# Zeroing the adjacency table in 16 transfers ahead of the first loads and 12 among them, and placing message pieces two by two

**Trace summary.** One profiled execution on the slowest core, in us unless ns is written; L12 is line 12 of the kernel. 1 busy time (PEld: TensorE's weight loads), 2 busy tenths in 40 slices (PEclk: granted clock), 3 DMA queues, 4 the chain that ended last, 5 costly groups with the idle time before them and its releaser, 6 DMA issues.

```text
span 9206.0 us, 200051 instructions
## 1 busy us (share of the span) xinstructions
PE 8256.4 (90%) x68152; PEld 5959.0 (65%) x68152; DVE 6367.2 (69%) x13575; ACT 3680.1 (40%) x10806; POOL 5262.3 (57%) x4703
## 2 busy tenths in 40 slices
PE   1499999999986799899659999999999998999998
PEld 1366666666633679488547777766777776777776
DVE  2488889999953221322235555559999998999998
ACT  5245444444431000200015555554555554555554
POOL 0588878878872000000017777727777776877775
PEclk9999999999975789799669999989999998999998
DMA  8733333333306778487663333322222222222221
GB/s 303 250 92 100 103 118 103 105 105 104 103 15 244 290 273 322 159 304 291 257 256 83 83 83 83 83 64 56 53 54 54 53 54 44 54 53 54 53 54 38
DMA packets 894188, 1162.35 MB, mean 126 GB/s; under 512 B 238584, under 2 KB 782746, under 8 KB 893230
## 3 DMA queue, kind: packets, MB, share of 16 engines
q1 hardware_dynamic: 699724, 1078.21, 34.8%
q0 software_dynamic: 150336, 28.94, 3.9%
q10 hardware_dynamic: 43426, 45.70, 1.6%
HBM read 1018.20 MB, written 133.22 MB: 125 GB/s over the span
## 4 chain that ended last, share of the span: by engine, by line
PE 55%; DVE 22%; issue 7%; DMA 5%; POOL 5%; SPq 4%; ACT 1%; DVEq 0%; ACTq 0%
PE ps L865 17%; PE ps L944 10%; PE ps L745 8%; DVE msg L2081 5%; DMA arena<-adj 5%; POOL arena L691 5%; PE ps L734 4%; DVE arena L2074 4%; PE ps L823 4%; DVE dinv L2074 4%; PE ps L882 3%; SPq L606 3%; DVE invdeg L1516 2%; DVE dinv L1516 2%; PE ps L830 2%
## 5 line engine op out<-in xcount | busy, mean ns | idle before, releaser
L691 POOL DMA_INDIRECT arena<-tab,x_all x3030 | 3247.0, 1072 | 3077.5 <-DMA tab<-stage 2136.8
L709 POOL DMA_INDIRECT adj<-acc x1616 | 1961.7, 1214 | 558.5 <-issue 470.0
L944 PE MATMUL ps<-arena 128*128 128x192 bf16 (+1 forms) x16464 | 1169.3, 234 | 191.5 <-DMA arena<-adj 190.6
L944 PEld LDWEIGHTS ps<-arena 128*128 128x128 bf16 x16464 | 1119.6, 103 | 248.8 <-DMA arena<-adj 218.6
L1138 ACT ACTIVATE wide<-ps,not_all 128x256 bf16<-128x256 f32 x1616 | 741.0, 484 | 1196.8 <-PE ps L830 1196.8
L745 PE MATMUL ps<-dinv,acc 128*128 128x384 bf16 x5454 | 991.7, 339 | 46.2 <-DVE acc L1548 45.7
L1310 ACT ACTIVATE arena<-w_iota,rel 128x128 f32<-128x128 f32 x3232 | 988.7, 388 | 13.1
L745 PE MATMUL ps<-invdeg,acc 128*128 128x384 bf16 x5454 | 987.4, 338 | 2.8 <-issue 2.8
L745 PEld LDWEIGHTS ps<-dinv,acc 128*128 128x128 bf16 x5454 | 544.9, 104 | 442.9 <-issue 149.5
L745 PEld LDWEIGHTS ps<-invdeg,acc 128*128 128x128 bf16 x5454 | 543.5, 104 | 394.9 <-issue 99.6
L1687 DVE TENSOR_TENSOR arena<-hot_a,threes 128x1024 bf16<-128x1024 bf16 x606 | 738.5, 1219 | 0.0
(11 more groups left out here) (334 smaller groups left out, 13508.4 us busy)
## 6 DMA issues: line engine op xcount, KB each, us to landing
arena<-adj SPq DMA_DIRECT2D x588, 896.0 KB, 6.8
x_all<-src_parts SPq DMA_DIRECT2D x606, 192.0 KB
arena<-rels SPq DMA_DIRECT2D x202, 512.0 KB
arena<-tab SPq DMA_DIRECT2D x1616, 64.0 KB
adj<-zero SPq DMA_DIRECT2D x28, 3136.0 KB, 28.0
arena<-rT SPq DMA_DIRECT2D x404, 128.0 KB
arena<-tab,x_all POOLq DMA_INDIRECT x3030
adj<-acc POOLq DMA_INDIRECT x1616
```

Source lines behind the costliest of these rows:

```text
L691: pool.indirect_dma_start(G[b][:, u, :], None, TABLE[PHASES[p]], bass.IndirectOffsetOnAxis(ap=idx[:, t:t + 1], axis=0)).then_inc(gathered[ ...
L709: pool.indirect_dma_start(adj_cells, bass.IndirectOffsetOnAxis(ap=pair[:, t, 0:1], axis=0), pair16[:, t, 2:3], None).then_inc(celled[g], 16)
L944: last = mm(ps[:, 2 * par + u // 2, u % 2 * W:(u % 2 + 1) * W], ring[i][:, s, u * P:(u + 1) * P], rows[:, j * SC + s, :, :].rearrange("p k ...
```

**Old kernel.**

| | before |
|---|---|
| measured, median of 3 | 9203.67 us |
| profiled execution, its own time / its span | 9207.99 / 9206.0 us |
| busy: PE, DVE, ACT, POOL | 90%, 69%, 40%, 57% |
| first and last start of a scatter (POOL L709) | 368.3 and 2824.5 us |
| scatters: busy, mean | 1961.7 us, 1214 ns |
| placing (DVE L1687), 606 of them | 738.5 us, 1219 ns each |
| last store of node rows: issued; stores take | 212.41 us; 8.2 to 8.3 us to landing |
| zeroing transfers (SPq L606), issue to landing | median 28.0 us |

**Task.**

```
# 0: tensor-product messages over edges, summed by node
m   = silu(einsum('ei,ej,ijh->eh', x[col], edge_attr_8, W_msg_tp) * c) @ W_msg_lin * c2
agg = segment_sum(m, row, num_segments=6250)
x   = layernorm(x + (x + silu(einsum('ni,nh,ihk->nk', x, agg, W_upd_tp) * c3) @ W_upd_lin * c2))
# 1: six GCN layers (enc 3, dec 3), each:
#    agg = segment_sum(h[src] * dinv[src] * dinv[dst], dst) + h * dinv**2 + b
x   = layernorm(x + tanh(h6))
# 2: segment_max(x[src] * edge_weight, dst) @ W.T + b
# 3: twice: w = relu(edge_attr_13 @ f1 + b) @ f2 + b; messages, segment_sum, GRU cell
```

**Modification.**

`ZEROS_LATE` goes from 4 to 12. 16 zeroing transfers stay ahead of the first loads, one follows the third batch, and 11 follow every second batch of the first six turns, which are unrolled for this. The GpSimd program still waits for all 28 before its first scatter. `hot_a`, the one-hot of the low source bits, holds each value twice side by side, and `place` multiplies over pairs, so that both inputs and the output have pairs of neighbouring bf16 values innermost. The results are the same values in the same places. `NG` is 14, so `NG - 4` is the 10 it was.

```diff
-        hot_a = sb("hot_a", [P, HT, A8], bf16)
+        hot_a = sb("hot_a", [P, HT, A8, 2], bf16)
...
-        ZEROS_LATE = 4
+        ZEROS_LATE = 12
+        ZERO_TURNS = 6
...
             edge_loads0(0, range(3))
-            zero_table(ZEROS - ZEROS_LATE, ZEROS)
-            edge_loads0(0, range(3, SL))
-            with sp.Fori(1, FULL) as it:
+            zeroed = ZEROS - ZEROS_LATE + 1
+            zero_table(zeroed - 1, zeroed)
+            for turn in range(ZERO_TURNS):
+                for b in range(SL):
+                    if turn > 0 or b >= 3:
+                        edge_loads0(turn, [b])
+                        if b % 2 == 1:
+                            zero_table(zeroed, zeroed + 1)
+                            zeroed += 1
+            assert zeroed == ZEROS
+            with sp.Fori(ZERO_TURNS, FULL) as it:
                 edge_loads0(it, range(SL))
...
-                if G == 10:
+                if G == NG - 4:
...
             def place(h, i):
-                tt(placed[h][:, i, :, :, :], hot_a[:, :, :].unsqueeze(3).to_broadcast([P, HT, A8, 16]),
-                   threes[h][:, :, i, :].unsqueeze(2).to_broadcast([P, HT, A8, 16]), ALU.mult).then_inc(v.sem, 1)
+                tt(placed[h][:, i, :, :, :].rearrange("p u a (f c) -> p u a f c", c=2),
+                   hot_a[:, :, :, :].unsqueeze(3).to_broadcast([P, HT, A8, 8, 2]),
+                   threes[h][:, :, i, :].rearrange("p u (f c) -> p u f c", c=2).unsqueeze(2)
+                   .to_broadcast([P, HT, A8, 8, 2]), ALU.mult).then_inc(v.sem, 1)
...
-                tt(hot_a[:, :, :], w["iota"][:, 0:A8].unsqueeze(1).to_broadcast([P, HT, A8]),
-                   src_a[:, ds(k * HT, HT)].unsqueeze(2).to_broadcast([P, HT, A8]), ALU.is_equal).then_inc(v.sem, 1)
+                tt(hot_a[:, :, :, :], w["iota"][:, 0:A8].unsqueeze(1).unsqueeze(3).to_broadcast([P, HT, A8, 2]),
+                   src_a[:, ds(k * HT, HT)].unsqueeze(2).unsqueeze(3).to_broadcast([P, HT, A8, 2]), ALU.is_equal
+                   ).then_inc(v.sem, 1)
```

More of the change, by code:

```diff
@@ L1494, in place_ends @@
                     ts(sevens, w["iota"][:, 1:GR], float(GR), None, ALU.mult).then_inc(ends_placed, 1)
-                elif G == 11:
+                elif G == NG - 3:
                     placed_by(3)
@@ L1498, in place_ends @@
                     nc.vector.tensor_copy(block_f, block_i).then_inc(ends_placed, 1)
-                elif G == 12:
+                elif G == NG - 2:
                     placed_by(5)
@@ L1503, in place_ends @@
                     ts(block_112, block_f, float(PK), None, ALU.mult).then_inc(ends_placed, 1)
-                elif G == 13:
+                elif G == NG - 1:
                     placed_by(7)
```

**Effect.** The kernel now needs 1.3% less time.

The changed kernel takes 9087.79 us (median of 6, 9082.64 to 9089.94) against 9204.25 us for the kernel before (median of 6). The ratio is 0.9873 with a 95% interval of 0.9861 to 0.9886: 116 us faster. The profiled execution took 9089.21 us, its span is 9087.4 us.

The account below looks back on a forecast made before the run. Two chains bound the kernel: the TensorE-paced message pass, started by SyncE's loads, and GpSimd's scatters, expected to stay ahead of the block loads. 75 us from the earlier start less 5 for queued loads gave 9134 us, range 9112 to 9195.

Parts of the forecast that it names:

- loads queued behind late ones: Message pass: loads queued behind late zeroing transfers were allowed 5 us against the 75 us gained.
- cheaper placing alone gives the pass nothing: Message pass: TensorE paces it at 10.83 us a batch; VectorE's three placings of 1.22 us fit under that.
- The earlier start: SyncE ahead of the pass: first loads go out some 8 zeroing transfers, 75 us, earlier; pass and node stage follow.
- The scatters: GpSimd's 1616 scatters: start near 530 us, about 1.37 us each in the pass, end at 2729, ahead of block loads at 2767.
- The forecast's other side: Placing keeps 1.22 us or scatters 1.54 us: block loads start near 2934 us, about 9295 us; chance of slower 0.14.
- The placing's own length: VectorE's placing, with pairs side by side, was expected to take some 0.65 us in place of 1.22.

**Why the prediction was right on the direction and wrong on the size.**

The prediction was a gain of 70 us, as 75 us from fewer zeroing transfers ahead of the first loads less 5 for loads queued behind late ones, with a time of at least 9112 us. Measured is a gain of 116 us, 9088 us. Two things in it failed: the claim that cheaper placing alone gives the pass nothing, and a stall of 21 us that its sum left out. The main cause of the gain is that the message pass ends 117 us earlier (2476 in place of 2593 us), and the node stage and the block loads follow it by the same amount. In the pass, 72 us come from its earlier start, 21 us from a stall that is gone, and 22 us from shorter batches: 33 us won by the cheaper placing, less 11 us that the late transfers gave back.

**The earlier start: right in size, not in its reason.** The first loads went out at 243.4 us in place of 301.3, and the first sums of the pass started at 265.1 in place of 336.9. The prediction took the sixteenth zeroing transfer and the stored node rows as what would end last, near 226 us. In the changed kernel SyncE is done with them by 227 us and then waits for VectorE's opening of the pass, and VectorE waits for the last of the counting operations that ScalarE does ahead of the pass (timeline of the changed kernel):

```profile
240.87 1.65 ACT L1111 ACTIVATE stage<-invdeg,acc 128x1632 bf16<-128x1632 f32 x1
242.73 0.19 DVE L1678 TENSOR_SCALAR tile_n<-acc 128x52 f32<-128x52 f32 x1 [90.51 <-ACT stage L1111]
...
243.18 0.19 DVE L1682 CAST idx_n<-tile_n 128x52 int32<-128x52 f32 x1
243.37 0.35 SPq L617 DMA_DIRECT2D arena<-rels  x1
```

In the kernel before, the same counting ended at 239.5 us, so this bound could have been read ahead of the forecast. The issue moved by only 58 us. Of the other 14, 12 came between issue and TensorE's first expansion: 7.6 us (243.4 to 250.9), where before it was 19.4 (301.3 to 320.7) with zeroing transfers still under way in front. The last 2 lie in the first batch. That 72 us came out near the 75 us forecast is in part luck: 58 were set by ScalarE, and 14 came from a quicker start behind the issue that the prediction did not name. SyncE waited from 227 to 243 us, so still fewer transfers ahead should not by themselves bring the issue forward; no run tried it.

**The step that failed: "cheaper placing alone gives the pass nothing".** It was read from the steady stretch, where TensorE is busy without a gap and a batch takes 10.83 us. There it is true: batches 57 to 201 take 1559.9 us before and 1559.6 after. But in the first 56 batches ScalarE also does a 1.01 us operation a batch for other tables, and in nine turns a table load of 1.28 us ahead of the message, and there VectorE's third placing came late. TensorE then waited 1.54 us, and behind four of seven such waits its granted clock fell from 1.00 to the lower level (0.50 in 2 us just behind one of them) and a batch's 48 sums took 9.80 us in place of 8.07, so that such a wait cost twice its own length. With the placing at 0.68 us in place of 1.22, put alone into the kernel before, the kernel took 9180.9 us, 25 us less. With ScalarE's operation moved to later turns and the old placing, the same batches took 18.5 us less, as the same slack is won from the other side. The whole kernel gained 7.5 us at the median, which is not clear of the spread: 8 us were lost again in later batches, and in the profiled run the scatters, which landed last at 2842.4 us, held the first block load where it was before (2842.6 us).

**The term that the sum lacked: the stall behind the third batch's loads.** Before, four transfers of 3136 KB stood in a row there. SyncE was held in issuing them for 20.8 us, and VectorE waited 23.9 us for the next batch's data. The profile showed this ahead of the forecast, as "issue" in the chain that ended last (start, length, what), and it was left out:

```profile
346.61 23.90 issue
```

With the new placing and only these four spread over two turns, the kernel took 9156.8 us, 24 us less than with the new placing alone (9180.9). In the changed kernel, between batches 1 and 2, 21 us of this remain as gain, and later zeros give some back. Batches 2 to 57 take 621 us beside the twelve late transfers, 615.5 beside four spread ones, and 610 with the old zeroing: up to 11 us, where 5 were allowed. The starts batch by batch divide these 11 us: 3.8 lie in batches 2 to 7, where the stall of the old zeroing is also partly caught up, 5.6 in batches 20 to 22, and 1.5 in batch 41, which four spread transfers lost as well. In batch 20 it was not a load that came late. ScalarE waited 4.13 us for a small store of its own, issued among the late zeroing transfers, where this wait was 1.25 us with the new placing alone:

```profile
494.43 0.60 ACTq L1184 DMA_DIRECT2D ends<-zero  x1
499.61 0.31 ACT L1156 ACTIVATE msg<-mpre 128x128 f32<-128x128 f32 x1 [4.13 <-DMA ends<-zero]
```

**The scatters: right.** The forecast was a start at 530, 1.37 us each in the pass, an end at 2729 us and a place off the critical path. Measured are 517.5, 1.35 and 2697 us, with block loads at 2725. What holds this up is the placing, and this is the main point of the case: the zeroing alone is a loss. With the new zeroing and the old placing the kernel took 9294.7 us, 89 us slower than before. The scatters kept 1.54 us each, the last landed at 2945 us, and the block loads waited for it. The forecast's other side, 9295 us if the scatters kept their pace, was right in its mechanism, but that it met the 9294.7 us to within 1 us is luck: the block loads started at 2945 us and not at 2934, and the time came out 89 us longer where the loads were 103 us later. So the two halves of the change are worth +89 and -25 us alone, which adds up to a loss of 64, and -116 us together.

How a shorter VectorE operation speeds a GpSimd queue is seen in the timeline, first the new zeroing with the old placing, then the changed kernel:

```profile
1498.94 1.21 DVE L1696 TENSOR_TENSOR arena<-hot_a,threes 128x1024 bf16<-128x1024 bf16 x1
1499.43 1.56 POOL L718 DMA_INDIRECT adj<-acc  x1 [0.30 <-issue]
1501.30 0.97 POOL L718 DMA_INDIRECT adj<-acc  x1 [0.31 <-issue]
```

```profile
1502.35 0.69 DVE L1696 TENSOR_TENSOR arena<-hot_a,threes 128x1024 bf16<-128x1024 bf16 x1
1502.95 0.42 DVE L1693 TENSOR_SCALAR wide<-invdeg 128x784 bf16<-128x784 f16 x1
1503.10 1.12 POOL L718 DMA_INDIRECT adj<-acc  x1 [0.31 <-issue]
...
1504.30 0.74 DVE L1710 TENSOR_SCALAR arena<-arena,lane 128x1024 f32<-128x1024 f32 x1
1504.52 1.36 POOL L718 DMA_INDIRECT adj<-acc  x1 [0.30 <-issue]
```

A scatter that starts within a placing ends 0.84 us after the placing's end (1500.15 to 1500.99) and takes 1.56 us; one that meets none takes 0.97. So what a scatter loses is what is left of the operation in which it starts, and a shorter placing leaves less. In the changed kernel the placing is over before this scatter begins. Placings are not alone in this: the scatter at 1503.10 ends 0.85 us after the 0.42 us operation at 1502.95, and the one at 1504.52 ends 0.84 us after the 0.74 us operation at 1504.30, both with one tensor input. The Trainium skill (SBUF — State Buffer, "Who interferes with whom") says that a VectorE instruction with two SBUF inputs contends with a GpSimd instruction that reads SBUF. The trace agrees, by the 1.56 against 0.97 us. The product of the same size with one input in PSUM is not met in this way: the scatter beside it at 1506.18 us took 0.96.

The placing's own length: 0.65 us was expected and 0.68 measured, for 1024 bf16 results that took 1.22. The Trainium skill (VectorE: DVE Perf Modes, "Mode 2×_1P — pack two bf16 into one 32-bit read") asks for 16-bit operands with a step of plus or minus one, aligned to 4 bytes. The old pattern repeated one value of `hot_a` sixteen times innermost; the new one has pairs of neighbours in every operand. The measured ratio of 1.8 (1.22 to 0.68 us) agrees with that; no run varied the type or the alignment.

What stays open: with the new placing alone, the profiled run was 43 us shorter than before, its block loads started 33 us earlier, and the median run was 25 us shorter. The profiled run was the fastest of seven, and the traces do not say how the others differ.

**What to carry to other kernels.**

A steady stretch says what bounds the steady stretch. Ahead of a claim that an engine has slack, look at the batches in which the other engines do extra work, and at the longest "issue" piece in the pass's part of the chain: here they held 43 of the 116 us. When work is moved later, price the pace of what must now catch up: the same zeroing costs 89 us beside a placing of 1.22 us (9205.6 to 9294.7) and gains 93 us beside one of 0.68 (9180.9 to 9087.8). Large transfers in a row on the queue that also carries the loads stop the loads: four of them cost 24 us. One at a time between the loads they cost less, up to 11 us for twelve, half of it through a small store of another engine.

**What the runs showed of the hardware that had not been expected.**

- TensorE waits of 1.54 to 1.55 us in an otherwise full stretch were followed by a granted clock at the lower level and 48 matmuls of 9.80 us in place of 8.07 in four of seven cases, and by 8.12 us in three. With the new zeroing and the old placing it was two of six. Waits of 0.59 to 0.60 us, ten of them with the signs moved late, were never followed by it, and the three of 3.10 to 3.39 us in the kernel before always. What decides between the two outcomes of the 1.54 us wait stays open.
- SyncE's issue of a 3136 KB transfer took 0.40 us when it stood alone, and four in a row took 20.82 us.
- A scatter on GpSimd that starts within one of VectorE's placings ends 0.83 to 0.86 us after it in all but a few cases, whether the placing is 1.22 or 0.68 us long. The same holds for the `TENSOR_SCALAR` operations of 0.42 us (784 bf16 values, scatters of 1.13 us at the mean in the changed kernel) and of 0.75 us (1024 f32 values, 1.36 us), which have one tensor input. Beside the product that reads PSUM and beside the `TENSOR_REDUCE` of 1.22 us the scatters took 0.97 us, as undisturbed ones do.
- ScalarE's table load of 1.28 us came once a turn in turns 1 to 4 and 10 to 13 of the kernel before, and it stayed there when the sign operation was moved away. When that edit made one loop of turns 10 to 17, it came in turns 14 to 17 too.
